# Layer 1 of a two-layer convolution stack: the upper 64 partitions' loads and stores on GpSimd's queue

## The edit

SyncE keeps the loads and stores of the stripe on partitions 0 to 63. Those of the stripe on partitions 64 to 127 are issued by GpSimd, on the queue that also reads ahead, in one fixed order of its program: in a body, for each slot, a chunk, the store of the slot, a chunk, the refill of the slot (which waits until the store has landed); in the last body three chunks, store and load of slot 0, three chunks, store and load of slot 1, the first two chunks of the image after the next, then slots 2 and 3. At the start all four upper loads stand ahead of the first chunks. The halves have semaphores of their own, and ScalarE waits for both.

```diff
--- before.py
+++ after.py
@@ -358,6 +358,8 @@
         o_ps = k.psum(st, "ps_o", [P, 2, 512])
         loaded = [k.sem(f"p_loaded{s}") for s in range(SLOTS)]
         stored = [k.sem(f"p_stored{s}") for s in range(SLOTS)]
+        upper_in = [k.sem(f"p_upper_in{s}") for s in range(SLOTS)]
+        upper_out = [k.sem(f"p_upper_out{s}") for s in range(SLOTS)]
         tiled = k.sem("p_tiled")
         y_made, y_moved = k.sem("p_y_made"), k.sem("p_y_moved")
         z_made, z_moved = k.sem("p_z_made"), k.sem("p_z_moved")
@@ -365,7 +367,6 @@
         measured, gathered = k.sem("p_measured"), k.sem("p_gathered")
 
         Y_MOVED, Z_MADE, Z_MOVED, O_MADE, O_ADDED = 1, 2, 1, 2, 1
-        BOTH = 2 * 16
         xv = d["x"].rearrange("n (h c) (s r) w -> n s c h (r w)", h=PARTS, r=PATCH)
         x1v = d["x1"].rearrange("n (h c) (s r) w -> n s c h (r w)", h=PARTS, r=PATCH)
 
@@ -380,12 +381,10 @@
             def _(sp):
 
                 def load(slot, n, pair):
-                    for i in range(2):
-                        sp.dma_start(xt[i * PC:(i + 1) * PC, slot, :, :], xv[n, pair * 2 + i]).then_inc(loaded[slot], 16)
+                    sp.dma_start(xt[0:PC, slot, :, :], xv[n, pair * 2]).then_inc(loaded[slot], 16)
 
                 def store(slot, n, pair):
-                    for i in range(2):
-                        sp.dma_start(x1v[n, pair * 2 + i], xt[i * PC:(i + 1) * PC, slot, :, :]).then_inc(stored[slot], 16)
+                    sp.dma_start(x1v[n, pair * 2], xt[0:PC, slot, :, :]).then_inc(stored[slot], 16)
 
                 for slot in range(SLOTS):
                     load(slot, 0, slot)
@@ -398,7 +397,7 @@
                         store(slot, n, i * SLOTS + slot)
                         if load_n is not None:
 
-                            sp.wait_ge(stored[slot], n * (BODIES * BOTH) + i * BOTH + BOTH)
+                            sp.wait_ge(stored[slot], n * (BODIES * 16) + i * 16 + 16)
                             load(slot, load_n, load_i * SLOTS + slot)
 
                 with sp.Fori(0, NB - 1) as n:
@@ -409,14 +408,60 @@
                     turn(NB - 1, i, NB - 1, i + 1)
                 turn(NB - 1, LAST, None, None)
                 for slot in range(SLOTS):
-                    sp.wait_ge(stored[slot], NB * (BODIES * BOTH))
+                    sp.wait_ge(stored[slot], NB * (BODIES * 16))
 
             @block.gpsimd
             def _(pool):
-                with pool.Fori(1, NB) as m:
-                    with pool.Fori(0, STAT_CHUNKS // 2) as j:
+
+                def load(slot, n, pair):
+                    pool.dma_start(xt[PC:2 * PC, slot, :, :], xv[n, pair * 2 + 1]).then_inc(upper_in[slot], 16)
+
+                def store(slot, n, i):
+                    pool.wait_ge(measured, n * (GPI // 2) + i * (BODY // 2) + slot * (GPP // 2) + GPP // 2)
+                    pool.dma_start(x1v[n, (i * SLOTS + slot) * 2 + 1], xt[PC:2 * PC, slot, :, :]).then_inc(upper_out[slot], 16)
+
+                def refill(slot, n, i):
+                    pool.wait_ge(upper_out[slot], n * (BODIES * 16) + i * 16 + 16)
+                    load(slot, n, (i + 1) * SLOTS + slot)
+
+                def chunk(m, j, slot):
+                    norm.load(pool, norm.loaded_ahead, m, j, slot)
+
+                def ends(n, slot):
+
+                    store(slot, n, LAST)
+                    if n + 1 < NB:
+                        pool.wait_ge(upper_out[slot], n * (BODIES * 16) + LAST * 16 + 16)
+                        load(slot, n + 1, slot)
+
+                for slot in range(SLOTS):
+                    load(slot, 0, slot)
+                for slot in range(2):
+                    chunk(1, slot, slot)
+                for n in range(NB):
+                    with pool.Fori(0, LAST) as i:
+                        for slot in range(SLOTS):
+                            if n + 1 < NB:
+                                chunk(n + 1, i * CHUNKS + slot * 2 + 2, 0)
+                            store(slot, n, i)
+                            if n + 1 < NB:
+                                chunk(n + 1, i * CHUNKS + slot * 2 + 3, 1)
+                            refill(slot, n, i)
+                    if n + 1 < NB:
+                        for j in range(2, 5):
+                            chunk(n + 1, LAST * CHUNKS + j, j % 2)
+                    ends(n, 0)
+                    if n + 1 < NB:
+                        for j in range(5, CHUNKS):
+                            chunk(n + 1, LAST * CHUNKS + j, j % 2)
+                    ends(n, 1)
+                    if n + 2 < NB:
                         for slot in range(2):
-                            norm.load(pool, norm.loaded_ahead, m, j * 2 + slot, slot)
+                            chunk(n + 2, slot, slot)
+                    ends(n, 2)
+                    ends(n, 3)
+                for slot in range(SLOTS):
+                    pool.wait_ge(upper_out[slot], NB * (BODIES * 16))
 
             @block.tensor
             def _(pe):
@@ -520,13 +565,14 @@
                         to = at + AHEAD
                         if more or not tail or to < BODY:
                             if to % GPP == 0:
-                                act.wait_ge(loaded[to // GPP % SLOTS],
-                                            n * (BODIES * BOTH) + (i + to // BODY) * BOTH + BOTH)
+                                for half in (loaded, upper_in):
+                                    act.wait_ge(half[to // GPP % SLOTS], n * (BODIES * 16) + (i + to // BODY) * 16 + 16)
                             if tail and to == BODY:
                                 act.wait_ge(norm.chain, n * CHAIN + (CHAIN + AT_MINUS))
                             to_tiles(n + 1 if tail and to >= BODY else n, to)
 
-                act.wait_ge(loaded[0], BOTH)
+                act.wait_ge(loaded[0], 16)
+                act.wait_ge(upper_in[0], 16)
                 act.wait_ge(norm.chain, AT_MINUS)
                 for at in range(AHEAD):
                     to_tiles(0, at)
```

## The computation

```
def _L0_conv_ref(x, w_proj, fft_filter):
    P = 8
    y = jnp.einsum('oc,bchw->bohw', w_proj, x)
    ...
    yp = y.reshape(b, c, H // P, P, W // P, P).transpose(0, 1, 2, 4, 3, 5)
    f = jnp.fft.rfft2(yp.astype(jnp.float32))
    f = f * fft_filter
    yp = jnp.fft.irfft2(f, s=(P, P))
    y = yp.transpose(0, 1, 2, 4, 3, 5).reshape(b, c, H, W)
    return y[:, :, :h, :w]
...
x = x + _L0_conv_ref(_gn(x), L0_conv_w_proj, L0_conv_fft_filter)   # _gn: 32 groups, mean and variance over the image
x = x + _L1_conv_ref(_gn(x), ...)                                 # fractional and plain Fourier transforms
```

## Baseline

| | |
|---|---|
| median of 3 runs | 7419.31 us (7409.56 to 7421.67) |
| the profiled execution | 7444.72 us, span 7442.9 us, mean granted TensorE clock 0.914 |
| TensorE matmul busy over the span | 6268.6 us (84%) |
| VectorE busy | 4002.6 us (54%) |
| ScalarE busy | 2397.8 us (32%) |
| GpSimd busy | 548.4 us (7%) |
| SyncE's DMA queue | 960.31 MB, 53.2% of 16 engines' span |
| GpSimd's DMA queue | 453.04 MB, 19.2% of 16 engines' span |
| layer 1 in the trace | from 193 us (first load of x) to about 2590 us |

### Profiler output for the unedited kernel

The page is one execution under the profiler, slowest core; times in us unless marked ns, Lnnn a source line. Parts: engine busy times, 40 slices in busy tenths (PEclk is TensorE's granted clock), DMA queues, the critical chain, the costliest instruction groups (busy, mean ns, idle before and its releaser), DMA issues. The chain is left out here.

```text
span 7442.9 us, 113640 instructions
## 1 busy us (share of the span) xinstructions
PE 6268.6 (84%) x45126; PEld 3755.2 (50%) x45126; DVE 4002.6 (54%) x6814; ACT 2397.8 (32%) x4658; POOL 548.4 (7%) x941
## 2 busy tenths in 40 slices
PE   0889999999999857999988899989898988899533
PEld 0677788788788623455443454443454443444100
DVE  6678788788766613464144654144663154663222
ACT  0434444344344313543233322233332234332000
POOL 0000000000000010000110011100001100001100
PEclk9999999999999878999999899989899989899655
DMA  7989899899888594004956578955569955666788
GB/s 278 241 251 264 228 273 274 228 271 269 221 178 183 120 215 101 20 22 105 265 141 175 121 189 218 264 146 149 143 174 237 267 135 131 164 163 178 203 227 213
DMA packets 325341, 1421.67 MB, mean 191 GB/s; under 512 B 36308, under 2 KB 37108, under 8 KB 259188
## 3 DMA queue, kind: packets, MB, share of 16 engines
q1 hardware_dynamic: 222976, 960.31, 53.2%
q0 software_dynamic: 101056, 453.04, 19.2%
q10 hardware_dynamic: 820, 1.33, 0.0%
HBM read 911.23 MB, written 503.32 MB: 190 GB/s over the span
## 5 line engine op out<-in xcount | busy, mean ns | idle before, releaser
L435 PE MATMUL ps_y<-w_proj,x_tiles 64*128 64x192 f32 x12288 | 1141.7, 333 | 34.9 <-ACT x_tiles L505 32.0
L1200 PE MATMUL ps<-branches,w_conv 48*64 48x512 f32 x3072 | 551.0, 796 | 580.7 <-DMA branches<-r 402.8
L435 PEld LDWEIGHTS ps_y<-w_proj,x_tiles 64*128 64x128 f32 x12288 | 1016.3, 191 | 37.2 <-issue 37.0
L1543 DVE TENSOR_TENSOR x_out<-ps,x_out 128x1024 f32<-128x1024 f32 x384 | 469.6, 1223 | 865.1 <-PE ps L1200 864.9
L460 PEld LDWEIGHTS ps_o<-basis,z_basis 64*128 64x128 f32 x12288 | 743.4, 191 | 317.0 <-issue 314.8
L516 ACT ACTIVATE y_px<-ps_y 128x768 f32<-128x768 f32 x512 | 415.3, 811 | 1296.8 <-PE ps_y L435 1296.8
L460 PE MATMUL ps_o<-basis,z_basis 64*128 64x64 f32 x12288 | 814.9, 280 | 3.3 <-DVE x_rows L556 2.4
L505 ACT ACTIVATE x_tiles<-x_rows,minus_mean 128x256 f32<-128x256 f32 x1536 | 662.4, 497 | 29.6 <-DMA x_rows<-x 29.6
L546 DVE TENSOR_TENSOR z_basis<-ps_z,gain 128x768 f32<-128x768 f32 x512 | 486.6, 950 | 319.5 <-PE ps_z L447 294.1
L556 DVE TENSOR_TENSOR x_rows<-ps_o,x_rows 128x768 f32<-128x768 f32 x512 | 488.7, 955 | 169.3 <-PE ps_o L460 169.2
L1114 PE MATMUL ps<-plane,w_conv 64*64 64x512 f32 x3072 | 404.8, 662 | 180.1 <-DMA plane<-x 179.7
(11 more groups left out here) (155 smaller groups left out, 7256.3 us busy)
## 6 DMA issues: line engine op xcount, KB each, us to landing
x_rows<-x SPq DMA_DIRECT2D x128, 1536.0 KB, 17.4
x<-x_rows SPq DMA_DIRECT2D x128, 1536.0 KB, 16.1
plane<-x SPq DMA_DIRECT2D x256, 768.0 KB, 10.9
x_out<-x SPq DMA_DIRECT2D x256, 768.0 KB, 8.9
out<-x_out POOLq DMA_DIRECT2D x256, 768.0 KB, 8.4
stat_ring<-x POOLq DMA_DIRECT2D x96, 1536.0 KB, 13.9
stat_ring<-x SPq DMA_DIRECT2D x32, 1536.0 KB, 6.9
branches<-r SPq DMA_DIRECT2D x256, 192.0 KB, 9.4
```

Source lines behind the costliest of these rows:

```text
L435: ins = nc.tensor.matmul(y_ps[:, i, t * C:(t + 1) * C], xr[rows, slot, h, t * P:(t + 1) * P], k.w_proj[rows, n, h, :], start=(h == 0), sto ...
L1200: ins = mm(out_ps[b * 64:(b + 1) * 64, half, :], k.w2[rows, h, :], br[rows, slot, b, :], start=True, stop=True)
L1543: v.tensor_tensor(part, out_ps, part, ALU.add).then_inc(o_summed, 1)
```

## On the chip

The edit cost 5.0% of the run time.

The kernel takes 7788.26 us (median of 4 runs, 7782.14 to 7801.1) where it took 7415.88 us (4 runs) before: ratio 1.0501, 95% interval 1.0484 to 1.0519, 372 us slower.

The account below looks back on a forecast made before the run. The prediction took TensorE to set the pace in layer 1, with only the start, GpSimd's statistics chunks and image ends able to move the time. Its terms, +8 +10 +15 -5 -7, gave +21: 7440 us, range 7385 to 7490.

Parts of the forecast that it names:

- the start: Before layer 1's first tiles: 12 us gained by parallel halves, lost again to a late first chunk with about 8 more: +8.
- the last bodies: Last quarter of three images: chunk 5 waits for a store and stands behind its load, 5 us each: +15.
- the last store: End of layer 1: two halves no longer follow each other, so some 5 us are freed: -5.
- better drain: DMA transfers of x in layer 1: halves of 64 partitions in parallel may drain faster: -7 us.
- The direction and the place: Layer 1: loads of x cost TensorE nothing in the steady stretch, chunks behind stores come late; slower had chance 0.43.
- steady term: Steady part of layer 1: a chunk behind a store lands after about 16 us against about 18.6 allowed, some late: +10.
- strongest other side: Layer 1: parallel halves lift the DMA rate, chunk waits and part of image-end stalls vanish: -45 us, 7375 us; faster 0.33.

## Looking back

### Why the prediction was wrong

The prediction forecast 7440 us, slower by 21, from a sum of +8 at the start, +10 in the steady part, +15 in the last bodies (the last quarters of three images), -5 at the last store and -7 for a better drain of the DMA engines. The kernel took 7788 us, 372 more than before.

**The main cause.** Each chunk of the reading ahead now stands behind a 1.5 MB store or load of x in GpSimd's queue. A chunk lands after 23.9 us in the median instead of 13.9, and one behind a store after 26.8. The ring holds two chunks, so the landing of a chunk and the 17.1 us until VectorE has folded it in and the next one is issued add up to the cycle in which two chunks pass: 43.9 us, where TensorE's work for that cycle is 34.4. 31 cycles ran so, and the steady part of layer 1 grew by 299 us. Two runs show that the chunk's place is the cause. With the chunks issued just ahead of the same transfers on the same queue the kernel took 7469.88 us. With the upper stripe on ScalarE's queue and the chunks alone on GpSimd's it took 7429.34, beside 7424.88 for the kernel before.

The Trainium skill, "DMA: Bandwidth & Descriptors", sections "Queues, rings and completion order" and "Two DMAs through the same engine are not ordered", has each DMA engine start the descriptors of one queue in order and go round the queues that have work. By that rule a chunk behind a store starts behind it, and one on a queue of its own does not wait for it; the landing times here, 26.8 us behind a store and 15.9 us with the chunks alone on the queue, agree.

**The direction and the place were right.** The prediction had it that the loads of x cost TensorE nothing in the steady part, that VectorE works in order, and that chunks behind a store would be late. All three hold: the waits for chunks went from 48.9 to 385.4 us, while the one wait for x stayed at the start.

**The step that failed is the steady term, +10 us, on the ground that a chunk behind a store lands after about 16 us, so that some are late.** That term measured 299 us. The landing was 26.8 us, not 16. The prediction gives no sum for its 16; it is about what three transfers of 1.5 MB side by side take at 300 GB/s, an estimate. In the trace the store that stands ahead of the chunk takes 16 us from its issue (987.21 to about 1003), and the chunk lands 12 us after it. SyncE's store is done after 10 us, and its refill comes in (997.29) beside them, so that the DMA engines are full when the chunk is due (share 1.02 from 1011 to 1017 us). The second fault is that lateness was priced as an occasional wait, where it is a loop: once landing exceeds 34.4 - 16.3 = 18.1 us, every cycle is longer by the difference. The allowance itself was about right, 18.6 us, though from four groups of 4.65 us, which in the steady part take 4.3 each. A landing of 26.8 gives 26.8 - 18.1 = 8.7 us a cycle by this rule; with folding stretched by 0.8 us in the slow cycle it comes to 9.5, and 9.6 was measured.

**The clock was not in the sum.** In the cycle looked at, 9.6 us are 5.7 us of standing and 3.9 us of matmuls at clock 0.50 behind it. Over the whole cycle the clock fell to 0.88. Whoever prices a stop by its wait alone gets a little over half of what it costs here.

**The better drain did not come.** -7 us was put on halves in parallel draining faster. With the upper stripe on ScalarE's queue the time is within 0.2% of before, and from 260 to 1960 us that kernel moved 259 GB/s, as the kernel before did. In the changed kernel, slices of 20 us with the DMA engines at a share of 0.98 or more show 237 to 264 GB/s (260 to 1960 us), where the kernel before has 215 to 347 in such slices, with a median of 277. The Trainium skill, "DMA: Bandwidth & Descriptors", section "Rules for kernel authors", says of two transfers to disjoint partition halves not to bother, since both spread over the same engines; the run with the upper stripe on ScalarE's queue, ratio 1.0006, agrees.

**The start was roughly right in its sum and wrong in its reason.** The prediction had 12 us gained for the first tiles, as two halves no longer follow each other, and lost again with 8 more, since the first chunk comes late. The first tiles came 20.3 us after the first load instead of 27.1, a gain of 7. The first chunk was read 57.0 us after the first load instead of 42.3. Together, the first result came 4.9 us earlier and the first pair of stripes took 18.9 us longer, a loss of 14. The gain did not come from halves in parallel. With the upper loads on ScalarE's queue beside SyncE's, the first tiles took 27.8 us. They took 20.3 us, as in the changed kernel, with only the loads on GpSimd's queue and the stores on SyncE's. What those two share is that the first chunks stand behind the upper loads and do not compete with them.

**The last bodies were mis-sized too.** They were priced at 5 us an image, 15 in all, and grew by 46 us, from 508.2 to 554.6 us in three images. With the chunks ahead of the transfers in the first three bodies, and the last body all but unchanged, they grew by 17 us, near the forecast. With only the loads on GpSimd's queue they grew by 53. No run takes these numbers apart.

**The last store.** 5 us were put on it. The last store landed 18.0 us after the last addition onto x instead of 19.6, a gain of 1.6.

**The strongest other side was not the real one.** It was given as a gain, 7375 us. The case that came, a loop that runs about 10 us late each time around, was not among the cases that the range covered, 7385 to 7490.

### What to carry to other kernels

Before a stream is put on a queue, look who is on it already and how deep its ring is: with a ring of two, landing plus processing of one piece is the shortest cycle for two pieces, and here that sum had 4 us of room (30.2 against 34.4), while the transfer put ahead of it takes 16. A small ring whose pieces are waited for goes first in the queue or has a queue of its own; issuing each chunk ahead of the transfer of x instead of behind it was worth 318 us (7788.26 to 7469.88). And a queue whose engine the profile shows waiting for long (GpSimd's 1680.9 us before, in 94 waits for VectorE to free the ring) is not idle capacity when those waits are what keeps its one stream on time.

### What the runs showed of the hardware

- Two halves of equal size, issued half a microsecond apart, do not land together. In the changed kernel the lower store on SyncE's queue lands in 10.2 us, the upper one on GpSimd's in 16.3. With the upper one on ScalarE's queue, issued about 3 us behind the lower one, it is 13.0 and 16.5 from 260 to 1900 us. What makes the upper half slower stays open.
- After a stop of 5.7 us TensorE ran for about 8 us at a granted clock of 0.50 (24 matmuls in 4.12 us against 2.17), and then at full clock again.
- The DMA engines were full while TensorE stood (share 1.02 from 1011 to 1017 us) and nearly idle soon after (0.12 from 1025 to 1031 us). It was the order of the transfers that delayed the chunk: with it turned round, the same bytes cost the steady part nothing.
- The two streams put on GpSimd's queue do not cost what they cost together. With only the loads there the kernel lost 105 us, with only the stores 200, one run each, and with both 372. The parts add to 305 us.
